# An eight-core chain of four image layers: outputs of an even and an odd head share 32 rows, key constants in three semaphores, the MLP's first parts by token tile

## The chip, the cores and the metric

The kernel runs on the 8 cores of one Trainium2 chip. Each core works on one of the 8 images, with the same program and its own data, and no core talks to another. The metric is the device time of the slowest core, in microseconds. Engines are named as in the profile: PE (TensorE, matrix products), PEld (its weight loads), DVE (VectorE), ACT (ScalarE), POOL (GpSimd), SP (SyncE, which issues most DMAs).

## The reference

The input is 8 images of 16x16 tokens with 192 channels. Four layers follow each other; all arithmetic is in 32-bit floats.

```
L0, L3 (attention and MLP, 12 heads of 16, windows of 14x14):
  y = layernorm(x);  pad the image to 28x28, cut it into 4 windows of 196 tokens
  q, k, v = y @ qkv_w + qkv_b
  attn = softmax(q*hd**-0.5 @ k.T + rel_h[q] + rel_w[q])
  x  = x + merge(attn @ v) @ proj_w + proj_b
  x  = x + gelu(layernorm(x) @ mlp_w1 + mlp_b1) @ mlp_w2 + mlp_b2      # 192 -> 768 -> 192
L1: x = x + swish-like gate(layernorm(x) @ W1 + b1) @ W2 + b2          # 192 -> 12 -> 192
L2: x = x + irfft2(softshrink(block-diagonal complex MLP(rfft2(x))))
```

## The kernel before

A core holds its image as `x_res`, two tiles of 128 tokens with the channels along the row. Everything is placed by hand: each engine has one program, and semaphores (`wait_ge`, `then_inc`) order them. The order on an engine is the order in which its functions are called: for L0 and L3 `front_*`, `attention_*`, `mlp_*`.

Front: two tiles are normalised, turned (`transposes_pe`) and saved as `xnT`, then multiplied into queries, keys and values. `k_pair` holds the keys of every head pair in three slots, beside constants (`key_onehot`) that SP loads once, into six places, for both blocks. L528 computes the first scores.

Attention: 16 units, two to a call of `scores`. Twelve are full windows, one head each; units 8, 9, 12 and 13 hold the queries of the three border windows. For each unit PE makes the scores (L528, L545), DVE the maximum (L760), ACT the exponentials (L921), PE turns them (L565), and ACT or DVE saves them as `probsT` (L374). A unit's turned probabilities, times `v_win` with 32 columns for each head (16 of values, 16 of ones), give 32 rows of an output: four heads fill the 128 rows, so the 12 heads take three output tiles ("quads"): L590 full windows, L605 borders, L617 corners. The reciprocals of the sums are laid out by head on POOL (`widen_pool`), turned on PE (L581, `turn_inverse`), copied by ACT (L804) and multiplied in by DVE (L811, `oT`). The projection (L625) then takes three products for each token tile. The values of the border windows are copied by DVE (L912), between its work on the queries (L724).

MLP (`mlp_pe`, `mlp_act`, `mlp_dve`): DVE adds the projection (L862), takes the moments, ACT the root (L227), DVE normalises (L246), PE turns (L256), ACT and DVE save (L263, L269), ACT loads the table of Gelu (L199). Then six hidden tiles f: PE makes two products of 256 columns each (L698), ACT applies Gelu (L943), and PE multiplies each into the two output banks (L691, 192 columns, one for each token tile), two tiles later. Products by an idle operand (L189, `keep_warm`) fill PE's waits. Each product of 32-bit floats shows as two weight loads and two matmul rows, each transpose as one.

## Time and profile before

| | |
|---|---|
| Time, median of 2 runs | 132.8 us (126.01 and 139.58) |
| The profiled execution: time, span | 125.9 us, 124.1 us (core 1; cores from 123.4 to 124.1) |
| PE, PEld busy | 115.0 us, 93.6 us |
| ACT, DVE, POOL busy | 74.4 us, 69.6 us, 39.8 us |
| Chain that ended last: PE, DVE, ACT | 64%, 12%, 8% |
| First scores, both blocks | 16.3 us and 83.3 us |
| First addition of the projection, both blocks | 41.26 us and 108.31 us |

The span runs from a core's first to its last instruction; the device time lies 1.8 us above it. The two runs lie far apart, and the profiled execution agrees with the one of 126.01 us; what is worked out from its rows is set against its 125.9 us. A PE that is busy in the page is not at its peak, since matmuls overlap; the rows of its weight loads show its pace.

### The profile page before, as it was taken

The numbers are of one execution on the slowest core, as the hardware profiler recorded it, in microseconds if no ns is written. First come the engines' busy times: TensorE is split into PE (matmuls) and PEld (weight loads), VectorE is DVE, ScalarE is ACT, GpSimd is POOL, SyncE is SP. The second block draws the span as 40 slices with busy tenths as digits, with TensorE's granted clock in tenths as the row PEclk, the third lists the DMA queues.
The fourth block names the chain that finished last, engine by engine and source line by source line (L and its number), as shares of the span: only waits on it lengthen the run. The fifth ranks groups of instructions, "written<-read, shape, count | busy, mean of one in ns | idle before, by whom it ended". The sixth has DMA issues, their size and how long they took to land.

```text
span 124.1 us, 3404 instructions; the slowest of 8 cores (123.4 to 124.1 us)
## 1 busy us (share of the span) xinstructions
PE 115.0 (93%) x1324; PEld 93.6 (75%) x1324; DVE 69.6 (56%) x190; ACT 74.4 (60%) x232; POOL 39.8 (32%) x106
## 2 busy tenths in 40 slices
PE   6988879899999989998999999999979999999992
PEld 6876767567668879994778998898747677878981
DVE  5837347988783760067502582537897977382001
ACT  4386258699892574352636018829699986538330
POOL 8699712117230078017500003560024351000000
DMA  3627589200048871269400000000000000000001
GB/s 90 115 45 147 121 207 222 67 5 0 5 82 117 210 169 32 38 133 210 141 0 0 5 0 0 0 5 3 0 3 5 0 5 0 5 0 0 0 0 63
DMA packets 6691, 6.99 MB, mean 56 GB/s; under 512 B 722, under 2 KB 5714, under 8 KB 6676
## 3 DMA queue, kind: packets, MB, share of 16 engines
q1 hardware_dynamic: 6532, 6.69, 24.9%
q8 instruction: 10, 0.16, 0.5%
q10 hardware_dynamic: 144, 0.10, 0.2%
q14 instruction: 5, 0.04, 0.1%
HBM read 6.59 MB, written 0.20 MB: 55 GB/s over the span
## 4 chain that ended last, share of the span: by engine, by line
PE 64%; DVE 12%; ACT 8%; SPq 6%; DMA 4%; issue 4%; POOL 1%; ACTq 0%; DVEq 0%
PE ps L698 9%; PE ps L565 6%; SPq L194 6%; PE ps L691 6%; ACT probs L921 5%; PE ps L528 5%; PE ps L503 5%; PE ps L189 4%; DMA k_pair<-in_key_onehot 4%; PE ps L590 4%; PE ps L625 2%; PE ps L454 2%; PE ps L545 2%; DVE L_ln_stats L220 2%; PE ps L1090 2%
## 5 line engine op out<-in xcount | busy, mean ns | idle before, releaser
L921 ACT ACTIVATE probs<-ps,neg_max 112x196 f32<-112x196 f32 (+1 forms) x64 | 26.6, 448 | 3.0 <-DVE neg_max L760 3.0
L189 PE MATMUL ps<-idle_operand 128*128 128x128 f32 x130 | 18.8, 293 | 1.0 <-DVE idle_operand L1245 1.0
L760 DVE TENSOR_REDUCE neg_max<-ps 112x2 f32<-112x392 f32 (+1 forms) x32 | 16.7, 557 | 3.5 <-PE ps L528 2.9
L189 PEld LDWEIGHTS ps<-idle_operand 128*128 128x128 f32 x130 | 17.4, 207 | 1.7 <-DVE idle_operand L1245 1.0
L565 PE MATMUL ps<-constants_and_vectors,probs 112*98 112x112 f32 (+1 forms) x128 | 17.0, 268 | 1.5 <-DVE probsT L374 1.0
L565 PEld LDWEIGHTS ps<-constants_and_vectors,probs 112*98 112x98 f32 (+1 forms) x128 | 12.1, 127 | 6.2 <-issue 3.5
L921 ACT ACTIVATION_READ_ACCUMULATOR probs<-ps,neg_max 112x1 f32 (+1 forms) x64 | 14.7, 229 | 0.0
L199 ACT ACT_TABLE_LOAD x9 | 11.5, 1283 | 1.3 <-PEq L1325 1.1
L698 PE MATMUL ps<-xnT,L_w 96*128 96x256 f32 x48 | 11.9, 383 | 0.2
L528 PE MATMUL ps<-k_pair,q_pair 64*112 64x196 f32 x96 | 10.5, 344 | 1.2 <-DMA k_pair<-in_key_onehot 1.2
L876 DVE TENSOR_TENSOR x_res<-x_res,ps 128x192 f32<-128x192 f32 x4 | 1.4, 354 | 17.0 <-PE ps L691 17.0
L374 DVE COPY probsT<-ps 98x448 f32<-98x448 f32 (+1 forms) x16 | 9.9, 631 | 1.5 <-PE ps L565 1.5
L374 ACT COPY probsT<-ps 98x448 f32<-98x448 f32 (+1 forms) x16 | 8.7, 554 | 2.6 <-PE ps L565 2.5
L528 PEld LDWEIGHTS ps<-k_pair,q_pair 64*112 64x112 f32 x96 | 7.4, 172 | 3.7 <-issue 2.4
L943 ACT ACTIVATE hT<-ps,constants_and_vectors 128x256 f32<-128x256 f32 x12 | 5.7, 472 | 7.4 <-PE ps L698 7.4
L698 PEld LDWEIGHTS ps<-xnT,L_w 96*128 96x128 f32 x48 | 8.8, 190 | 1.4 <-ACT xnT L263 0.6
L691 PE MATMUL ps<-L_w,hT 128*128 128x192 f32 x48 | 9.5, 330 | 0.0
L765 POOL TENSOR_SCALAR probs<-probs,border_inv 128x196 f32<-128x196 f32 x8 | 7.2, 902 | 6.4 <-DVE border_inv L770 6.4
L691 PEld LDWEIGHTS ps<-L_w,hT 128*128 128x128 f32 x48 | 8.2, 190 | 0.8 <-ACT hT L943 0.4
L386 POOL COPY k_pair<-constants_and_vectors 32x1176 f32<-32x1176 f32 (+1 forms) x8 | 7.3, 918 | 2.1 <-DVE x_n L246 1.7
L724 DVE SCALAR_TENSOR_TENSOR q_pair<-ps,constants_and_vectors,q_pair 128x256 f32<-128x256 f32 x12 | 5.4, 479 | 4.5 <-PE ps L503 4.4
L263 ACT ACTIVATE xnT<-ps,constants_and_vectors 96x128 f32<-96x128 f32 x10 | 4.3, 453 | 5.7 <-PE ps L256 5.6
(113 smaller groups left out, 190.2 us busy)
## 6 DMA issues: line engine op xcount, KB each, us to landing
L_w<-in_L_conv_mlp_w SPq DMA_DIRECT2D x4, 576.0 KB, 8.3
k_pair<-in_key_onehot SPq DMA_DIRECT2D x6, 98.0 KB, 3.0
L_w_proj<-in_L_proj SPq DMA_DIRECT2D x2, 288.0 KB, 5.6
L_rel_pos<-in_L_rel_pos SPq DMA_DIRECT2D x16, 24.5 KB, 2.3
L_w_qkv<-in_L_qkv SPq DMA_DIRECT2D x2, 192.0 KB
vectors_along_channels<-in_along SPq DMA_DIRECT2D x1, 384.0 KB, 6.8
L_w_qkv<-in_L_qkv SPq DMA_DIRECT2D x2, 144.0 KB, 2.9
dft<-in_dft SPq DMA_DIRECT2D x1, 288.0 KB, 7.5
```

Source lines behind the costliest of these rows:

```text
L189: nc.tensor.matmul(ps[:, bank, 0:128], idle[:, :], idle[:, :], start=True, stop=True)
L194: queue.dma_start(dst, src).then_inc(done, 16)
L199: nc.scalar.activation(unused[:, n:n + 1], epsilon[:, 0:1], function)
L374: copy(probsT[:, u, 0:cols], PT[u][:, 0:cols]).then_inc(pt_saved[by_vector(u)], 1)
L386: nc.gpsimd.tensor_copy(k_pair[rows, slots, 1:WINDOWS, :].rearrange("c s w k -> c s (w k)"), k_bias[rows, 0:n].rearrange("c (s o) -> c s o ...
L528: mm = nc.tensor.matmul(S[bank][0:QHALF, t, :], q_pair[rows, par, slot, QHALF * t:QHALF * t + QHALF], k_pair[rows, slot, 0, :], start=True ...
L565: mm = nc.tensor.transpose(PT[u][:, at:at + q], probs[0:q, u % RING, t, HALF * k:HALF * k + HALF], start[0:q, 0:q])
L691: return nc.tensor.matmul(ps[:, Y_BANKS[t], 0:C], hT[:, f, 128 * t:128 * t + 128], w2[:, f, :], start=f == 0, stop=f == FT - 1)
L698: mm = nc.tensor.matmul(ps[:, H_BANKS[f % 3], 0:TOK], w1[:, k, 128 * f:128 * f + 128], xnT[0:CH, k, :], start=k == 0, stop=k == 1)
L760: nc.vector.tensor_reduce(neg_max[0:rows, u % RING, :], S[s_bank(u)][0:rows, :, :], AXX, ALU.max, negate=True).then_inc(max_done, 1)
L765: op(probs[:, u % RING, t, :], probs[:, u % RING, t, :], border_inv[:, u % RING, t:t + 1], None, ALU.mult).then_inc(border_ready[t], 1)
L921: ex = nc.scalar.activation(probs[0:rows, u % RING, t, :], S[s_bank(u)][0:rows, t, :], ACT.Exp, bias=neg_max[0:rows, u % RING, t:t + 1], a ...
```

## The change

- Output tiles: two instead of three. Heads of a pair (one even, one odd) share 32 rows: in `v_win` the even head's values stand in columns 0 to 15, the odd head's in 16 to 31, and zeros beside them, so both accumulate into the same rows. The first tile sums heads 0 to 7 (two groups of four, L590's successor twice), the second holds heads 8 to 11 with ones in the free columns, which carry the projection's bias. The output products stay as many; inverse turns, copies to `inverse_image`, multiplications into `oT` and projection products go from three to two for each block. The turn of the second tile stands ahead of its products instead of behind them.
- The key constants' six loads, in the same order, count on three semaphores, one for each slot. The first scores wait for slot 0, the next for slot 2, the pair (0, 1) for slot 1.
- The border windows' values are copied by ACT, after unit 3's exponentials, instead of by DVE.
- The MLP's first two hidden tiles are computed by token tile (`STEPS`): tiles 0 and 1 of token tile 0 (128 columns), then the second token tile is turned, then hidden tiles 0 and 1 of token tile 1, then the other four over 256 columns. The second tile's 1/root goes from ACT and DVE to DVE and POOL. Gelu's table is loaded before the first save. `keep_warm` ahead of the turn has 5 products instead of 7.

```diff
-QUAD_HEADS = [(0, 4, 2, 6), (1, 5, 3, 7), (8, 10, 9, 11)]
-BORDER_UNITS = [(8, 9), (8, 9), (12, 13)]
+OUT_HEADS = [((0, 4, 2, 6), (1, 5, 3, 7)), ((8, 10, 9, 11),)]
+BORDER_UNITS = [(8, 9), (12, 13)]
...
+STEPS = [(0, (0,)), (1, (0,)), (0, (1,)), (1, (1,))] + [(f, (0, 1)) for f in range(2, FT)]
...
+        v_parts = v_win[:, :, :, :].rearrange("k n (a e) (c d) -> k n a (e c) d", e=2, d=HD)
+        values, beside = v_parts[:, :, :, 0:4:3, :], v_parts[:, :, :, 1:3, :]
...
                     pe.wait_ge(k_placed, 4)
-                    pe.wait_ge(kv_loaded, 16 * len(kv_loads))
+                    pe.wait_ge(kv_loaded[0], 32)
+                if pair == 1:
+                    pe.wait_ge(kv_loaded[2], 32)
+                if pair == PAIRS.index(("full", 0, 1)):
+                    pe.wait_ge(kv_loaded[1], 32)
...
-                outputs_full(pe, 0)
+                outputs_full(pe, 0, 0)
                 scores(pe, 5)
                 pair_transposes(pe, 3)
-                turn_inverse(pe, 0)
                 scores(pe, 6)
                 pair_transposes(pe, 4)
-
+                outputs_full(pe, 0, 1)
                 pe.wait_ge(q_ready, len(Q_ORDER))
-                outputs_full(pe, 1)
-                turn_inverse(pe, 1)
+                turn_inverse(pe, 0)
                 scores(pe, 7)
                 pair_transposes(pe, 5)
+                outputs_border(pe, 0, 1)
+                transposes(pe, 12)
                 pe.wait_ge(inv_copied, 1)
-                outputs_border(pe, 0).then_inc(pv_done, 1)
-                transposes(pe, 12)
-                pe.wait_ge(inv_copied, 2)
-                outputs_border(pe, 1).then_inc(pv_done, 1)
+                outputs_border(pe, 0, 2).then_inc(pv_done, 1)
                 transposes(pe, 13)
                 pair_transposes(pe, 7)
                 outputs_corner(pe).then_inc(corner_done, 1)
+                turn_inverse(pe, 1)
+                for w in (1, 2):
+                    outputs_border(pe, 1, w)
+                outputs_full(pe, 1, 0).then_inc(pv_done, 1)
+                pe.wait_ge(proj_loaded, 16 * len(proj_loads))
                 pe.wait_ge(o_saved, 1)
-                outputs_border(pe, 2)
-                outputs_full(pe, 2).then_inc(pv_done, 1)
-                turn_inverse(pe, 2)
-                pe.wait_ge(proj_loaded, 16 * len(proj_loads))
-                for quad in range(2):
-                    pe.wait_ge(o_saved, quad + 1)
-                    projection(pe, 0, [quad])
+                projection(pe, 0, 0)
                 pe.wait_ge(corner_saved, 1)
-                projection(pe, 1, range(1))
+                projection(pe, 1, 0)
...
-                pe.wait_ge(o_saved, QUADS)
-                projection(pe, 0, [QUADS - 1]).then_inc(proj_done, 1)
-                projection(pe, 1, [QUADS - 2])
+                pe.wait_ge(o_saved, OUTS)
+                projection(pe, 0, 1).then_inc(proj_done, 1)
                 pe.wait_ge(corner_saved, 2)
-                projection(pe, 1, [QUADS - 1]).then_inc(proj_done, 1)
-                keep_warm(7, IDLE_BANKS[0])
-                for t in range(TILES):
-                    N2.transposes_pe(pe, t)
+                projection(pe, 1, 1).then_inc(proj_done, 1)
+                keep_warm(5, IDLE_BANKS[0])
+                N2.transposes_pe(pe, 0)
...
+                for step, (f, tiles) in enumerate(STEPS):
+                    if step == 2:
+                        N2.wait_saved(pe, 1)
+                    if step >= 3:
+                        pe.wait_ge(h_saved, step - 2)
+                    n = 128 * len(tiles)
                     for k in range(2):
-                        mm = nc.tensor.matmul(ps[:, H_BANKS[f % 3], 0:TOK], w1[:, k, 128 * f:128 * f + 128],
-                                              xnT[0:CH, k, :], start=k == 0, stop=k == 1)
+                        mm = nc.tensor.matmul(ps[:, H_BANKS[step % 3], 0:n], w1[:, k, 128 * f:128 * f + 128],
+                                              xnT[0:CH, k, 128 * tiles[0]:128 * tiles[0] + n], start=k == 0, stop=k == 1)
                     mm.then_inc(h_product, 1)
-                    if f >= 2:
-                        pe.wait_ge(h_saved, f - 1)
-                        for t in range(TILES):
-                            if f < FT - 1:
-                                second_product(f - 2, t)
+                    if step == 1:
+                        N2.transposes_pe(pe, 1)
+                    if 2 <= step < len(STEPS) - 1:
+                        pe.wait_ge(h_saved, step - 1)
+                        for t in STEPS[step - 2][1]:
+                            second_product(STEPS[step - 2][0], t)
...
                 save_pt(nc.vector.tensor_copy, dve, UNITS - 4)
+                invert_dve(dve, 1)
                 save_outputs_dve(dve, 0)
-                save_outputs_dve(dve, 1)
...
+                attention_added(0)
+                dve.wait_ge(attn_added, 1)
+                N2.moments_dve(dve, 0)
+                attention_added(1)
+                N2.rstd_dve(dve, 0)
+                N2.normalise_dve(dve, 0)
+                dve.wait_ge(attn_added, 2)
+                N2.moments_dve(dve, 1)
+                N2.shifted_dve(dve, 1)
+                N2.save_dve(dve, [0])
+                N2.normalise_dve(dve, 1)
+                N2.save_dve(dve, [1])
...
+                    if u == 3:
+                        border_values_act(act)
                     if u >= 3 and u % 2:
                         save_pt(nc.scalar.copy, act, u - 3 if u < UNITS - 1 else u - 2)
-                    if u == 11:
+                    if u == 13:
                         copy_inverse_act(act, 0)
-                    if u == 13:
-                        copy_inverse_act(act, 1)
                 save_pt(nc.scalar.copy, act, UNITS - 2)
-                copy_inverse_act(act, 2)
...
             def mlp_act(act):
-                N2.save_act(act)
                 load_table(ACT.Gelu, 3 if first else 9)
-                for f in range(FT):
-                    act.wait_ge(h_product, f + 1)
-                    nc.scalar.activation(hT[:, f, :], ps[:, H_BANKS[f % 3], 0:TOK], ACT.Gelu, bias=b1[:, f:f + 1]
-                                         ).then_inc(h_saved, 1)
+                N2.save_act(act, [0])
+                for step, (f, tiles) in enumerate(STEPS):
+                    n = 128 * len(tiles)
+                    act.wait_ge(h_product, step + 1)
+                    nc.scalar.activation(hT[:, f, 128 * tiles[0]:128 * tiles[0] + n], ps[:, H_BANKS[step % 3], 0:n],
+                                         ACT.Gelu, bias=b1[:, f:f + 1]).then_inc(h_saved, 1)
+                    if step == 1:
+                        N2.save_act(act, [1])
...
```

First place: DVE behind the first four maxima; `v_win` are the border values. Before, DVE:

```order
L760 TENSOR_REDUCE neg_max<-ps 112x2 x4
L724 SCALAR_TENSOR_TENSOR q_pair<-ps,constants_and_vectors,q_pair 128x256 x2
L912 COPY v_win<-ps 28x12x16 x2
L912 COPY v_win<-ps 4x12x16
L724 SCALAR_TENSOR_TENSOR q_pair<-ps,constants_and_vectors,q_pair 128x256 x2
L760 TENSOR_REDUCE neg_max<-ps 112x2 x2
```

Now, DVE:

```order
L732 SCALAR_TENSOR_TENSOR q_pair<-ps,constants_and_vectors,q_pair 128x256 x2
L768 TENSOR_REDUCE neg_max<-ps 112x2 x4
L732 SCALAR_TENSOR_TENSOR q_pair<-ps,constants_and_vectors,q_pair 128x256 x4
L768 TENSOR_REDUCE neg_max<-ps 112x2 x2
L377 COPY probsT<-ps 98x448
```

The three copies left DVE. On ACT they now stand between the exponentials of unit 3 and the first save:

```order
L740 ACTIVATE q_pair<-qT,constants_and_vectors 128x256 x2
L929 ACTIVATE probs,sums<-ps,neg_max 112x196 x8
L920 COPY v_win<-ps 28x6x2x16 x2
L920 COPY v_win<-ps 4x6x2x16
L377 COPY probsT<-ps 98x448
L929 ACTIVATE probs,sums<-ps,neg_max 112x196 x4
```

Second place: PE at the end of the first block's attention, from the corner outputs to the projection. Before, PE:

```order
L617 MATMUL ps<-probsT,v_win 32x4 x24
L605 MATMUL ps<-probsT,v_win 32x14x2 x8
L605 MATMUL ps<-probsT,v_win 32x32 x8
L590 MATMUL ps<-probsT,v_win 32x14x14 x8
L581 MATMUL ps<-constants_and_vectors,inverse_by_head_columns 128x112 x2
L625 MATMUL ps<-L_w_proj,oT 128x192 x6
```

Now, PE:

```order
L627 MATMUL ps<-probsT,v_win 32x4 x24
L588 MATMUL ps<-constants_and_vectors,inverse_by_head_columns 128x112 x2
L613 MATMUL ps<-probsT,v_win 32x14x2 x8
L613 MATMUL ps<-probsT,v_win 32x32 x8
L598 MATMUL ps<-probsT,v_win 32x14x14 x8
L636 MATMUL ps<-L_w_proj,oT 128x192 x4
```

The turn of the inverses moved from behind the last full products to ahead of the border products, and the projection has 4 products instead of 6.

Third place: PE from the turn of the second normalisation into the MLP. Before, PE:

```order
L256 MATMUL ps<-constants_and_vectors,x_n 96x128 x4
L189 MATMUL ps<-idle_operand 128x128 x2
L698 MATMUL ps<-xnT,L_w 128x256 x6
L691 MATMUL ps<-L_w,hT 128x192 x2
L698 MATMUL ps<-xnT,L_w 128x256 x2
L691 MATMUL ps<-L_w,hT 128x192 x2
```

Now, PE:

```order
L259 MATMUL ps<-constants_and_vectors,x_n 96x128 x2
L192 MATMUL ps<-idle_operand 128x128 x2
L705 MATMUL ps<-xnT,L_w 128x128 x4
L259 MATMUL ps<-constants_and_vectors,x_n 96x128 x2
L705 MATMUL ps<-xnT,L_w 128x128 x2
L695 MATMUL ps<-L_w,hT 128x192
L705 MATMUL ps<-xnT,L_w 128x128 x2
L695 MATMUL ps<-L_w,hT 128x192
L705 MATMUL ps<-xnT,L_w 128x256 x2
L695 MATMUL ps<-L_w,hT 128x192
```

Four products of 128 columns come before the turn of the second token tile and four behind it. ACT in the same place, from the first root, before:

```order
L227 ACTIVATE L_ln_std<-L_ln_moments,epsilon 128x1 x2
L263 ACTIVATE xnT<-ps,constants_and_vectors 96x128 x2
L199 ACT_TABLE_LOAD
L199 ACTIVATE unused<-epsilon 128x1
L943 ACTIVATE hT<-ps,constants_and_vectors 128x256 x6
```

Now, ACT:

```order
L230 ACTIVATE L_ln_std<-L_ln_moments,epsilon 128x1
L202 ACT_TABLE_LOAD
L202 ACTIVATE unused<-epsilon 128x1
L266 ACTIVATE xnT<-ps,constants_and_vectors 96x128
L952 ACTIVATE hT<-ps,constants_and_vectors 128x128 x2
L266 ACTIVATE xnT<-ps,constants_and_vectors 96x128
L952 ACTIVATE hT<-ps,constants_and_vectors 128x128 x2
L952 ACTIVATE hT<-ps,constants_and_vectors 128x256 x4
```

The table load passed the first save, and the second save stands behind two Gelus.

## Rows read from the trace of the kernel before

**Rows 1.** The page: its first line and the shares of the chain by engine.

```profile
span 124.1 us, 3404 instructions; the slowest of 8 cores (123.4 to 124.1 us)
...
PE 64%; DVE 12%; ACT 8%; SPq 6%; DMA 4%; issue 4%; POOL 1%; ACTq 0%; DVEq 0%
```

**Rows 2.** Timeline, core 1: start us, us, engine, line, op, out<-in; first scores, first and second block.

```profile
16.29 1.30 PEld L528 LDWEIGHTS ps<-k_pair,q_pair 64*112 64x112 f32 x16 [1.45 <-issue]
...
83.33 1.30 PEld L528 LDWEIGHTS ps<-k_pair,q_pair 64*112 64x112 f32 x16 [0.31 <-issue]
```

**Rows 3.** Core 6: its span, and its first scores in the timeline.

```profile
core 6: 123.8 us, clock 1.000
...
16.00 1.30 PEld L528 LDWEIGHTS ps<-k_pair,q_pair 64*112 64x112 f32 x16 [0.94 <-issue]
```

**Rows 4.** Core 1's issues of the key constants, and how long such a load takes to land.

```profile
9.06 2.76 SPq L194 DMA_DIRECT2D k_pair<-in_key_onehot  x6
...
DMA to landing us min/median/max: 2.6/3.0/4.8
```

**Rows 5.** Timeline, core 1: border values, first saves; a small copy on ACT.

```profile
20.73 1.11 DVE L912 COPY v_win<-ps 28x192 f32<-28x192 f32 x3 [0.32 <-PE ps L489]
...
21.00 0.24 ACT L921 ACTIVATION_READ_ACCUMULATOR probs<-ps,neg_max 112x1 f32 x1
...
22.07 0.53 ACT L374 COPY probsT<-ps 98x448 f32<-98x448 f32 x1 [0.82 <-PE ps L565]
...
23.25 0.42 ACT L921 ACTIVATE probs<-ps,neg_max 112x196 f32<-112x196 f32 x1 [0.65 <-DVE neg_max L760]
...
34.49 0.33 ACT L804 COPY inverse_image<-ps 128x196 f32<-128x196 f32 x1
```

**Rows 6.** Timeline, core 1: one early turn of inverses, and the first block's tail.

```profile
29.23 0.24 PEld L581 LDWEIGHTS ps<-constants_and_vectors,inverse_by_head_columns 112*128 112x128 f32 x2
...
38.48 0.87 PE L590 MATMUL ps<-probsT,v_win 98*32 98x196 f32 x16
...
39.27 0.20 PEld L581 LDWEIGHTS ps<-constants_and_vectors,inverse_by_head_columns 112*128 112x128 f32 x2 [0.31 <-issue]
...
40.15 0.42 DVE L811 TENSOR_TENSOR oT<-ps,inverse_image 128x256 f32<-128x256 f32 x1 [1.46 <-ACT inverse_image L804]
...
41.26 0.35 DVE L862 TENSOR_TENSOR x_res<-x_res,ps 128x192 f32<-128x192 f32 x1 [0.48 <-PE ps L625]
```

**Rows 7.** Timeline, core 1: second normalisation and the first hidden products.

```profile
42.26 0.29 ACT L227 ACTIVATE L_ln_std<-L_ln_moments,epsilon 128x1 f32<-128x1 f32 x1 [0.70 <-DVE L_ln_moments L222]
...
44.05 0.94 ACT L263 ACTIVATE xnT<-ps,constants_and_vectors 96x128 f32<-96x128 f32 x2 [0.65 <-PE ps L256]
...
45.01 1.28 ACT L199 ACT_TABLE_LOAD   x1
...
45.05 2.02 PEld L698 LDWEIGHTS ps<-xnT,L_w 96*128 96x128 f32 x10 [0.29 <-ACT xnT L263]
...
46.41 0.46 ACT L943 ACTIVATE hT<-ps,constants_and_vectors 128x256 f32<-128x256 f32 x1
```

**Rows 8.** The chain in order of time: one root of a variance on GpSimd.

```profile
55.97 0.63 POOL L_ln_rstd L241
```

**Rows 9.** Timeline, core 1: paces of weight loads, and a hidden tile on ScalarE.

```profile
41.55 1.69 PEld L189 LDWEIGHTS ps<-idle_operand 128*128 128x128 f32 x14
...
48.23 0.79 PEld L698 LDWEIGHTS ps<-xnT,L_w 96*128 96x128 f32 x4
...
49.05 0.73 PEld L691 LDWEIGHTS ps<-L_w,hT 128*128 128x128 f32 x4
...
49.46 0.47 ACT L943 ACTIVATE hT<-ps,constants_and_vectors 128x256 f32<-128x256 f32 x1 [1.04 <-PE ps L698]
```

**Rows 10.** Stages: us, busy us of PE, PEld, DVE, ACT, POOL, granted clock, DMA share, GB/s.

```profile
41.30:45.10 3.80, 3.48 (x27) 2.85 (x25) 3.48 (x13) 1.84 (x7) 1.02 (x1) 1.00 1.00 228
...
45.10:53.70 8.60, 8.60 (x44) 7.76 (x45) 0.43 (x3) 4.85 (x10) 4.03 (x7) 1.00 0.23 48
```

226 lines of the change are left out of this document (110 added, 116 removed).

## The prediction

> **What bounds the kernel now.** I read the page first: its span and, more telling, the chain that ended last. PE has 64% of it, DVE 12% and ACT 8% [rows 1]. So the span is mostly PE's queue of products, cut by hand-overs in which another engine ends last. The busy shares say little here, so I then went through the timeline around each edit and asked at each place who ends last. Three kinds of places matter. The first scores of block L0 start after PE's weight loads stood idle for 1.45 us, where the same scores of block L3 show 0.31 [rows 2]. In the attention, ACT and DVE hand unit 4 its maximum late [rows 5]. And from the addition of the projection to the MLP, PE waits for a chain of small steps on DVE and ACT, after which it runs without a gap: its loads are busy 7.76 of 8.60 us [rows 10].
>
> **Key constants.** Slots 0 and 2 are the first four of six loads. All six issues take 2.76 us from 9.06, and a load lands 2.6 to 4.8 us after its issue [rows 4]; the fourth is issued by about 10.5 and so lands by 15.3 at the worst, by 13.5 at the median. The first scores could then start at 16.29 - (1.45 - 0.31) = 15.15. On core 1 the gain is 1.14 us, its span 124.1 would become 122.96. But the slowest core counts, and the cores do not wait equally: core 6 waits 0.94 and can give back only 0.63, so its 123.8 becomes 123.17 [rows 3]. It would then be the slowest; the other six come out below it in the same way. The gain is 124.1 - 123.17 = 0.93 us, once, since the loads are made for L0 only. Bounds: 0.6 and 1.15.
>
> **Border values, from DVE to ACT.** Three copies of 1.11 us in all stand on DVE ahead of the last two queries and the next maxima. ACT ends unit 3's exponentials at 21.00 + 0.24 = 21.24, waits 0.82 us for the transposes, saves at 22.07, and waits 0.65 us more for the maximum, until 23.25 [rows 5]. Without the copies DVE would be ready 1.11 us earlier, at 22.14. The copies now stand in ACT's first wait. No row shows such a copy on ACT; the nearest is L804's, the same operation with 196 columns, 0.33 us [rows 5]. Three take 0.99, from 21.24 to 22.23, and the save of 0.53 ends at 22.76: a gain of 0.49. The operations overlap a little when nothing is waited for (the save could begin at 22.07 if they do, which gives 0.65). I take 0.6. With the 0.45 us of L263 for each copy (0.94 us for two with a short wait between [rows 7]) it would be 0.12; the other end is 1.11, DVE's own. Queued behind the copies on ACT are the save and all later exponentials. PE's first full outputs wait for the copies too, but stand 4 us later. In both blocks: -1.2 us.
>
> **Two output tiles.** The output products stay as many, with zeros in half of the columns. What goes: one turn of inverses inside the stretch in which PE ends last. Its loads took 0.24 us [rows 6]; with the gap around it between 0.1 and 0.4 us, I take 0.24. Also one copy on ACT, one multiplication and one reciprocal on DVE, which had slack there; and two projection products, of which one stood behind the last wait on PE, but not ahead of the addition of token tile 0. These are at nothing while PE waits for DVE's `oT`. At the tail the last inverse turn moves ahead of the border products. Before, the full products end at 38.48 + 0.87 = 39.35, then come the turn, ACT's copy, and the multiplication at 40.15 [rows 6]. Now the turn (0.31 of gap, 0.20 of loads, about 0.1 to the next) delays the full products to 39.95, and the multiplication follows at 40.0. That is 0.15 us; if the turn finds no gap, 0.45. In both blocks: -0.5 and -0.3 us.
>
> **The MLP by token tile.** I count from the addition of token tile 0, at 41.26 [rows 6]. The root of tile 0 ends at 42.55, that is 1.29 [rows 7]. Before, the hidden products start at 45.05, at 3.79. Now Gelu's table is loaded at 1.29, ahead of the save; from the start of such a load to the next real operation 46.41 - 45.01 = 1.40 us pass [rows 7]. The save of 0.45 us then runs from 2.69, and PE starts at 3.2, 0.6 us earlier than before. Its turned input was there at 44.05, or 2.79, in the kernel before [rows 7], with the moments of tile 1 ahead of it on DVE; these now stand behind, which makes it 0.4 us earlier, so the table load is the last to end.
>
> Then the account turns. The eight weight loads of the first four small products take 8 x 1.69/14 = 0.97 us, at the pace of the idle products, which have 128 columns too [rows 9]. At 4.2 the second token tile is turned. Its normalisation is ready by then: it needs its moments, 0.63 us on POOL [rows 8] and the DVE operation, and has more than 2 us for them. But its save on ACT stands behind the Gelu of step 1. A step's loads end 0.44 us before its Gelu starts (48.23 + 0.79 and 49.46), about 0.1 less with half the columns, so that Gelu starts at 4.5. It takes 0.40 (0.47 for 256 columns [rows 9]), the save 0.45: PE begins step 2 at 5.35. It has stood idle for almost 1 us, behind a wait for both token tiles that the kernel before had passed at 3.79.
>
> From 5.35 PE's queue is full: four small products 0.97, four hidden tiles of 0.82 (48.23 to 49.05) 3.28, six second products of 0.36 (0.73 for two) 2.16 [rows 9]. It ends at 11.76. Before, the same point was at 3.79 + 6 x 0.82 + 6 x 0.36 = 10.87. The tail behind it (the last Gelu, the last products) is the same. So the MLP **loses** 0.9 us in each block: +1.8 us. Of this the head start gives 0.6; the idle time, the second turn in PE's queue and the loads of the small products (0.12 against half of 0.205) take it back. Bounds 0.7 to 1.1. The Trainium skill, ScalarE: Activation LUTs, section "What ACT_TABLE_LOAD costs", gives 1283 ns for the load and a drain of about 1380 ns with every switch. The trace agrees with the first (1.28 us) and not with the second: the next operation comes 1.40 us after the start. By the page each save would come 1.26 us later and the sum would be 127.3 us.
>
> **The sum.** -0.93 - 1.2 - 0.5 - 0.3 + 1.8 = -1.1 us. The profiled execution took 125.9 us, which agrees with the lower of the two runs (126.01) and not with the median of 132.8. I predict 124.8 us, 0.9% faster; that is within the 2% which a measurement of this kernel can tell from no change.
>
> **Rivals.**
> 1. The MLP is no loss. If the second tile's save were ready when PE has done its four small products, the idle 1 us in each block would go, and the sum is 124.8 - 2.0 = 122.8, 2.5% faster. For it: DVE and POOL are ready by 4.2. Against it: ACT's order, in which two Gelus come first. It also covers smaller gains that meet. 0.18.
> 2. ACT takes over in the attention: the copies of border values cost 0.45 each. Then only 0.12 instead of 0.6 is gained in each block: 125.8. ACT has hardly a wait in the rest of the attention, so nothing is given back later. 0.07.
> 3. The table load now follows ACT's root at once, where before it stood behind the saves. If in this place it took twice its row, 1.28 us more in each block, the save would end that much later: 124.8 + 2.6 = 127.4, 1.2% slower. Against it is the same load in the row, which also follows an operation at once. 0.03. The Trainium skill's drain, named above, would act in this way.
> 4. Slower than before by PE's clock. The granted clock is 1.00 in both stretches [rows 10]. Now PE's loads between the addition and step 2 are busy some 3.1 of 5.4 us (58%) where before they were 2.85 of 3.80 (75%). If the clock fell to 1.2 GHz there, each 2 us of low clock cost 1 us. The kernel is slower than before once the low stretches of both blocks exceed 2.2 us together, and one such stretch over a whole MLP (6.4 us of loads) gives 131. 0.04.
> 5. That the first scores go on waiting, since a core's fourth load lands late: 125.7. The median landing leaves 1.7 us. It is within the 2%: 0.03.
>
> **Chances and range.** The forecast has 0.65. With its bounds it spans 123.2 to 126.2; the case of the MLP without loss reaches down to 122.8 and a little below. So 122.7 to 126.2 holds 8 in 10. Faster by over 2% (below 123.4): rival 1 and the lowest part of the forecast, 0.24. Slower by over 2% (above 128.4): most of rival 4, 0.04. Within: 0.72.
>
> **What would show it.** Key constants: the idle time ahead of the first scores of L0 falls to about 0.3 us on all cores. Border values: three copies on ACT with no wait behind them, and exponentials of unit 4 about 0.6 us sooner after the first scores than the 6.96 us of before (23.25 - 16.29) [rows 2, 5]. Tail: the time from the first scores to the addition falls by 1.0 us from 24.97 (41.26 - 16.29). MLP: the hidden products start 3.2 us after the addition, PE idles ahead of the third step, and the last stretch ends 0.9 us later. I am wrong if PE starts step 2 before 4.8, or if the clock leaves 1.00.

## The result: 124.84 us, and a number that hides two opposite errors

The changed kernel takes 124.84 us at the median (124.64 to 127.31, 11 executions), the kernel before 127.23 us (126.01 to 139.58, 10 executions); the ratio is 0.9858, with a 95% interval of 0.9816 to 0.99. That is 1.4% faster, within the 2%. The forecast of 124.8 us met the number. It did so with a difference of 1.1 us from 125.9, where the medians differ by 2.4 us, the ratio stands for 1.8, and the two profiled executions differ by 0.4 (125.9 and 125.47). The medians take in the slow executions, in which some cores ran at a lower granted clock; the ratios leave them out. The runs below say why the differences disagree.

First the page of the profile after, as in [rows 1]: its first line, and the shares of the chain by engine and by line. Then the spans of two cores.

```profile
span 123.7 us, 3392 instructions; the slowest of 8 cores (121.8 to 123.7 us)
...
PE 61%; ACT 13%; DMA 7%; SPq 6%; DVE 6%; issue 3%; POOL 1%; ACTq 0%; POOLq 0%
PE ps L705 9%; PE ps L572 7%; DMA vectors_along_channels<-in_along 7%; SPq L197 6%; PE ps L695 6%; ACT probs L929 5%; PE ps L535 5%; PE ps L192 4%; PE ps L598 4%; PE ps L506 3%; PE ps L457 2%; PE ps L552 2%; ACT L202 2%; PE ps L636 2%; PE p
```

```profile
core 0: 121.9 us, clock 1.000
...
core 2: 123.7 us, clock 0.999
```

The others are at 121.8 to 122.4. Two things stand out. Seven cores gained 1.3 to 2.1 us against their own spans before (123.4 to 124.1), and core 2 gained 0.1. And the chain of core 2, the slowest, names a transfer, `vectors_along_channels`, with 7%.

**An undisturbed core.** Timeline of core 0 after (start us, us, engine, line, op; idle time in brackets): first scores, border values, the additions behind attention and MLP, and the second block's first scores.

```profile
15.15 1.30 PEld L535 LDWEIGHTS ps<-k_pair,q_pair 64*112 64x112 f32 x16 [0.31 <-issue]
15.73 1.21 POOL L398 COPY v_win<-vectors_along_channels 98x192 f32<-98x192 f32 x4 [0.72 <-DMA vectors_along_channels<-in_along]
19.96 0.96 ACT L920 COPY v_win<-ps 28x192 f32<-28x192 f32 x3
20.94 0.53 ACT L377 COPY probsT<-ps 98x448 f32<-98x448 f32 x1
21.37 0.43 ACT L929 ACTIVATE probs<-ps,neg_max 112x196 f32<-112x196 f32 x1
...
39.06 0.35 DVE L863 TENSOR_TENSOR x_res<-x_res,ps 128x192 f32<-128x192 f32 x1 [0.52 <-PE ps L636]
...
52.00 0.35 DVE L884 TENSOR_TENSOR x_res<-x_res,ps 128x192 f32<-128x192 f32 x1 [7.37 <-PE ps L695]
...
81.67 1.30 PEld L535 LDWEIGHTS ps<-k_pair,q_pair 64*112 64x112 f32 x16 [0.30 <-issue]
```

The wait ahead of the first scores is gone: 0.31 us idle, at 15.15 against 16.29 [rows 2]. Unit 4's exponentials start 6.22 us behind the first scores instead of 6.96. From first scores to addition is 23.91 us, 1.06 less than the 24.97 of [rows 2, 6]. From that addition to the one that ends the MLP is 12.94; in the kernel before, core 1:

```profile
53.65 0.35 DVE L876 TENSOR_TENSOR x_res<-x_res,ps 128x192 f32<-128x192 f32 x1 [8.17 <-PE ps L691]
```

53.65 - 41.26 = 12.39 us. So the MLP lost 0.55 us. These two distances, the **attention** (first L535 to first L863) and the **MLP** (first L863 to first L884), serve as the scale for the experiments: in every kernel the MLP's is the same within 0.03 us in both blocks and on all cores, the attention's within 0.25 us but for the cores that the table names. What lies between the blocks is 29.7 us in every kernel.

**The slowest core.** The same stretch on core 2:

```profile
20.22 1.21 POOL L398 COPY v_win<-vectors_along_channels 98x192 f32<-98x192 f32 x4 [5.35 <-DMA vectors_along_channels<-in_along]
21.51 0.98 ACT L920 COPY v_win<-ps 28x192 f32<-28x192 f32 x3 [1.41 <-POOL v_win L398]
22.94 0.43 ACT L929 ACTIVATE probs<-ps,neg_max 112x196 f32<-112x196 f32 x1
```

And its chain, at the place where the transfer stands:

```profile
12.01 8.09 DMA vectors_along_channels<-in_along
```

POOL fills the border windows of the values with their bias before real rows are copied over it. The bias comes in a 96 KB load that SP issues behind the key constants. It landed 3.6 us after its issue on core 0 and 8.1 us on core 2, so that ACT, with the three copies now in its queue ahead of a save and all further exponentials, stood for 1.41 us. First scores start at 15.15 on both cores, but unit 4's exponentials 22.94 - 21.37 = 1.57 us later than on core 0, and the span is 1.7 us longer. The prediction said that the copies stand in ACT's first wait; it never asked when their own input comes.

**The MLP** on core 0, for [rows 7] and [rows 9]:

```profile
40.38 1.28 ACT L202 ACT_TABLE_LOAD   x1
...
41.78 0.44 ACT L266 ACTIVATE xnT<-ps,constants_and_vectors 96x128 f32<-96x128 f32 x1
42.27 0.97 PEld L705 LDWEIGHTS ps<-xnT,L_w 96*128 96x128 f32 x8 [0.57 <-ACT xnT L266]
...
43.02 0.81 ACT L952 ACTIVATE hT<-ps,constants_and_vectors 128x128 f32<-128x128 f32 x2 [0.80 <-PE ps L705]
43.16 0.24 PEld L259 LDWEIGHTS ps<-constants_and_vectors,x_n 128*96 128x96 f32 x2
...
43.69 0.41 DVE L272 TENSOR_SCALAR xnT<-ps,constants_and_vectors 96x128 f32<-96x128 f32 x1 [0.98 <-PE ps L259]
43.73 0.44 ACT L266 ACTIVATE xnT<-ps,constants_and_vectors 96x128 f32<-96x128 f32 x1
44.23 0.52 PEld L705 LDWEIGHTS ps<-xnT,L_w 96*128 96x128 f32 x4 [0.83 <-ACT xnT L266]
...
45.72 0.78 PEld L705 LDWEIGHTS ps<-xnT,L_w 96*128 96x128 f32 x4
...
50.43 0.73 PEld L695 LDWEIGHTS ps<-L_w,hT 128*128 128x128 f32 x4
```

PE starts 3.21 us behind the addition (predicted 3.2), begins step 2 at 5.17 (5.35) after 0.83 us of idle time, and its last products at 11.37 (11.76). The stages for [rows 10] (columns as there) keep the granted clock at 1.00:

```profile
39.06:42.27 3.21, 2.27 (x18) 1.89 (x16) 2.60 (x10) 2.13 (x4) 0.54 (x1) 1.00 0.55 157
42.27:50.43 8.16, 7.57 (x46) 6.92 (x46) 1.32 (x4) 3.23 (x8) 5.08 (x8) 1.00 0.08 16
```

### The profile page after: what moved, and what is told of

It reads as the page before. It is cut to its first block, busy times and chain, and to the rows that moved or that the text cites. A ratio compares the mean times of both kernels' runs of the same rounds, so it can differ in the third digit from the quotient of the medians.

```text
span 123.7 us, 3392 instructions; the slowest of 8 cores (121.8 to 123.7 us)
## 1 busy us (share of the span) xinstructions
PE 112.9 (91%) x1320; PEld 91.9 (74%) x1320; DVE 67.4 (54%) x180; ACT 75.6 (61%) x238; POOL 39.6 (32%) x105
## 4 chain that ended last, share of the span: by engine, by line
PE 61%; ACT 13%; DMA 7%; SPq 6%; DVE 6%; issue 3%; POOL 1%; ACTq 0%; POOLq 0%
PE ps L705 9%; PE ps L572 7%; DMA vectors_along_channels<-in_along 7%; SPq L197 6%; PE ps L695 6%; ACT probs L929 5%; PE ps L535 5%; PE ps L192 4%; PE ps L598 4%; PE ps L506 3%; PE ps L457 2%; PE ps L552 2%; ACT L202 2%; PE ps L636 2%; PE ps L1101 2%
## 5 line engine op out<-in xcount | busy, mean ns | idle before, releaser
L192 PE MATMUL ps<-idle_operand 128*128 128x128 f32 x122 | 17.8, 294 | 1.0 <-DVE idle_operand L1260 1.0
L192 PEld LDWEIGHTS ps<-idle_operand 128*128 128x128 f32 x122 | 16.4, 207 | 1.7 <-DVE idle_operand L1260 1.0
L929 ACT ACTIVATION_READ_ACCUMULATOR probs<-ps,neg_max 112x1 f32 (+1 forms) x64 | 15.2, 237 | 0.0
L705 PE MATMUL ps<-xnT,L_w 96*128 96x128 f32 (+1 forms) x64 | 13.1, 332 | 1.9 <-ACT xnT L266 1.9
L952 ACT ACTIVATE hT<-ps,constants_and_vectors 128x128 f32<-128x128 f32 (+1 forms) x16 | 6.7, 420 | 10.8 <-PE ps L705 10.6
L705 PEld LDWEIGHTS ps<-xnT,L_w 96*128 96x128 f32 x64 | 10.0, 190 | 3.2 <-ACT xnT L266 2.8
L202 ACT ACT_TABLE_LOAD x9 | 11.5, 1283 | 1.3 <-PEq L1341 1.1
L535 PE MATMUL ps<-k_pair,q_pair 64*112 64x196 f32 x96 | 10.5, 344 | 0.0
L695 PE MATMUL ps<-L_w,hT 128*128 128x192 f32 x48 | 10.1, 330 | 0.0
L884 DVE TENSOR_TENSOR x_res<-x_res,ps 128x192 f32<-128x192 f32 x4 | 1.4, 354 | 15.4 <-PE ps L695 15.4
L535 PEld LDWEIGHTS ps<-k_pair,q_pair 64*112 64x112 f32 x96 | 7.4, 172 | 2.4 <-issue 1.5
L244 POOL TENSOR_TENSOR L_ln_rstd<-L_ln_std,exponent 128x1 f32<-128x1 f32 x4 | 2.3, 580 | 18.6 <-DVE L_ln_std L239 18.6
```

What stands on the lines that cost most here:

```text
L192: nc.tensor.matmul(ps[:, bank, 0:128], idle[:, :], idle[:, :], start=True, stop=True)
L202: nc.scalar.activation(unused[:, n:n + 1], epsilon[:, 0:1], function)
L535: mm = nc.tensor.matmul(S[bank][0:QHALF, t, :], q_pair[rows, par, slot, QHALF * t:QHALF * t + QHALF], k_pair[rows, slot, 0, :], start=True ...
L695: return nc.tensor.matmul(ps[:, Y_BANKS[t], 0:C], hT[:, f, 128 * t:128 * t + 128], w2[:, f, :], start=f == 0, stop=f == FT - 1, skip_group ...
L705: mm = nc.tensor.matmul(ps[:, H_BANKS[step % 3], 0:n], w1[:, k, 128 * f:128 * f + 128], xnT[0:CH, k, 128 * tiles[0]:128 * tiles[0] + n], s ...
L929: ex = nc.scalar.activation(probs[0:rows, u % RING, t, :], S[s_bank(u)][0:rows, t, :], ACT.Exp, bias=neg_max[0:rows, u % RING, t:t + 1], a ...
```

## Experiments

Twelve kernels ran, each against the kernel before on the same chip. Times are medians of six or more executions, ratios are against the kernel before. The distances are those defined above, in us, from each kernel's profiled execution (start of the rows named, all cores).

Kernels 1 to 4 ran on one chip, 5 to 8 on a second, 9 to 12 on a third. The kernel before took 127.40, 126.78 and 127.33 us beside them, and the median span of its cores was 123.8, 124.1 and 124.1 us. So a difference of two times from different chips, as every one below between kernel 3 and a kernel from 5 on, can be off by some 0.3 us; the distances of attention and MLP do not differ between the chips.

| kernel | us | ratio, 95% | first scores | attention | MLP |
|---|---|---|---|---|---|
| before | 127.23 | 1 | 15.5 to 16.3 | 25.0 | 12.4 |
| after | 124.84 | 0.9858 (0.9816 to 0.99) | 14.9 to 15.4 | 23.9; core 1 24.3, core 2 25.5 | 12.94 |
| 1 MLP of before | 124.22 | 0.9774 (0.9703 to 0.9845) | 15.0 to 15.3 | 23.9; core 4 25.2 | 12.4 |
| 2 bias ahead of slot 1 | 124.25 | 0.9789 (0.9731 to 0.9847) | 15.1 to 15.4 | 23.9 | 12.94 |
| 3 weights wait for bias | 124.03 | 0.9783 (0.9728 to 0.9839) | 15.0 to 15.4 | 23.9 | 12.94 |
| 4 border values on DVE | 127.44 | 0.9949 (0.9896 to 1.0002) | 15.0 to 15.4 | 24.6; core 1 25.1, core 3 26.0 | 12.94 |
| 5 before, weights wait | 125.96 | 0.9943 (0.9923 to 0.9964) | 15.7 to 16.3 | 25.0 | 12.4 |
| 6 = 3 + border on DVE | 125.86 | 0.994 (0.9917 to 0.9962) | 15.3 to 15.7 | 24.6 | 12.94 |
| 7 = 3 + one key wait | 125.25 | 0.9888 (0.9867 to 0.9909) | 15.3 to 16.5 | 23.9 | 12.94 |
| 8 = 3 + three tiles | 125.77 | 0.9938 (0.991 to 0.9965) | 15.2 to 15.5; core 4 16.4 | 24.2 | 12.94 |
| 9 = 3 + MLP of before | 123.55 | 0.9711 (0.9672 to 0.975) | 15.2 to 16.0 | 23.9 | 12.4 |
| 10 = 3 + earlier turn | 123.68 | 0.9737 (0.9683 to 0.9792) | 15.3 to 16.0 | 23.9 | 12.5 |
| 11 = 10 + save, then table | 124.18 | 0.9763 (0.9722 to 0.9803) | 15.3 to 15.8; core 1 17.6 | 23.9 | 12.8 |
| 12 = 9 + table, then saves | 124.55 | 0.9782 (0.9735 to 0.9829) | 15.3 to 16.1; core 1 17.4 | 23.9 | 13.0 |

**1. The MLP of before in the changed kernel.**

```
-                load_table(ACT.Gelu, 3 if first else 9)
-                N2.save_act(act, [0])
...
+                N2.save_act(act)
+                load_table(ACT.Gelu, 3 if first else 9)
+                for f in range(FT):
```

> This kernel is the changed one with the MLP of the kernel before: both token tiles are normalised, turned and saved before the first hidden product, every hidden product takes 256 tokens, the Gelu table is loaded behind the saves. Theory A (from the two traces: the last addition of an MLP comes 12.94 us behind the attention's addition in the changed kernel and 12.39 before): 0.55 us less per block, so 1.1 us less in all, about 123.7 for 124.8, on every core. Theory B (the prediction as recorded: 0.9 per block): 1.8 us less, about 123.0. Theory C (the token-tile order is a gain and what the traces show is one execution's chance): the time rises by some 0.5 us or stays.

The MLP's distance went to 12.4 in both blocks, and the spans of all cores but core 4 to 120.7 to 121.3: theory A, 0.55 us per block on each core. By the medians only 0.6 us came back, since in most executions one to three cores were again some 1 to 1.5 us behind the others; in the profiled one it was core 4, with 5.2 us of POOL waiting for the bias.

**2 and 3. The load of the bias.** Once issued two transfers earlier, once with the weights held back until it has landed.

```
+                    if slot == 1:
+                        sp.dma_start(along[:, 0:1, :], ...).then_inc(along_loaded[0], 16)
```

```
                 sp.dma_start(along[:, 0:1, :], ...).then_inc(along_loaded[0], 16)
+                sp.wait_ge(along_loaded[0], 16)
                 load(A0, "proj")
```

> This kernel is the changed one with the 96 KB load of the first vectors along the channels (which holds the values' bias) issued ahead of slot 1's two key constants instead of behind them. Theory A (in the slowest core of the changed kernel this load landed 8.1 us after its issue, and the border values copied by ScalarE stood waiting for it 1.41 us): it lands before 16 us on every core, the wait is gone, the slowest core is as the others, 122.0 to 122.4 for 123.7 of span, so about 123.6 us in all. Theory B (the landing is late because the queue shares its engines with the 2 MB of weights behind it, whatever stands one place ahead): it lands at 18 to 20 us still on some core and the time stays at 124.8. Theory C (the wait is nothing, the slowest core is slow for another reason): landing early, time as it was. If slot 1's constants come too late for it, the third pair's scores show a wait for them.

> This kernel is the changed one with SyncE waiting, behind its issue of the first vectors along the channels, until that load has landed, and only then issuing the projection's and the MLP's weights. Theory A (the late landing, 3.6 us on one core and 8.1 on another, comes of the weights issued behind it, which share the DMA engines): it lands 3 to 4 us after its issue on every core, before 16.5, and the slowest core falls by about 1.2 us, to 123.6 in all; the weights, wanted at 38 us only, come in time. Theory B (it is late because of what is ahead of it or because of other cores' traffic): landing and time stay, 124.8.

Issued earlier, the load took 4.6 to 6.5 us and POOL's fill began at 15.6 to 17.7: not before 16 on every core, as theory A had it, but early enough to end ahead of the copies at 19.9. With the weights behind it held back it took 3.8 to 4.9 us on the eight cores, against 3.6 to 8.1; theory A had 3 to 4. Both bring every core to 121.9 to 122.3 and the time down by 0.6 and 0.8 us, less than the 1.2 that theory A took from one execution's slowest core. Core 4 of the third kernel:

```profile
11.99 0.42 SPq L1172 DMA_DIRECT2D vectors_along_channels<-in_along  x1
...
16.70 1.21 POOL L398 COPY v_win<-vectors_along_channels 98x192 f32<-98x192 f32 x4 [1.85 <-DMA vectors_along_channels<-in_along]
...
19.92 0.97 ACT L920 COPY v_win<-ps 28x192 f32<-28x192 f32 x3
```

The other profiles agree. In the nine kernels in which the weights wait (3 and 5 to 12) the load took 3.5 to 5.8 us on all 72 cores; in the four in which they do not and the load keeps its place (before, after, 1, 4) it took up to 6.8, 8.1, 7.8 and 7.5. So the longest landings come of the 1.3 MB of weights issued behind it, and the wait for the bias is what made the slowest core slow. What spreads the landings between 3.5 and 5.8 us no run shows.

**4. Border values back on DVE.**

```
+                border_values_dve(dve)
...
-                    if u == 3:
-                        border_values_act(act)
```

> This kernel is the changed one with the border values copied by VectorE among its maxima, as in the kernel before, and not by ScalarE behind its fourth unit of exponentials. The prediction as recorded (0.6 us gained per block by the move): 1.2 us slower on cores that do not wait for the bias, about 126.0. Theory A (trace of after: first scores to addition is 1.06 us shorter per block with all edits of the attention together, of which this is the largest): 0.6 to 0.8 per block, but the slowest core, which in the changed kernel waits 1.4 us on ScalarE for the bias, loses less, so 0.3 to 1.2 in all. Theory B (the move is a loss because ScalarE's wait for the bias holds the exponentials): the time falls by up to 0.5 us.

The undisturbed cores lost 0.73 us per block, as theory A says; by the ratios (0.9949 for 0.9858) the kernel lost 1.2 us, the upper end of theory A. The median lies 2.6 us above the changed kernel's; half of the twelve executions had a slowest core of 126.1 to 129.2 us with a granted clock of 0.96 to 0.99, and no profile shows one of them. Core 3 of the profiled execution, and below it core 0:

```profile
19.51 1.20 POOL L398 COPY v_win<-vectors_along_channels 98x192 f32<-98x192 f32 x4 [4.80 <-DMA vectors_along_channels<-in_along]
20.82 1.11 DVE L923 COPY v_win<-ps 28x192 f32<-28x192 f32 x3 [1.64 <-POOL v_win L398]
...
23.34 0.42 ACT L932 ACTIVATE probs<-ps,neg_max 112x196 f32<-112x196 f32 x1 [1.97 <-DVE neg_max L768]
...
19.71 1.11 DVE L923 COPY v_win<-ps 28x192 f32<-28x192 f32 x3 [0.31 <-PE ps L492]
```

Behind the copies on DVE stand two queries and the maxima of the next unit, and ACT waits for those. This is the order of the kernel before. Its profiled execution happened to show no such wait (DVE's copies there waited 0.32 us, for PE [rows 5]). Undisturbed, DVE's copies begin 4.43 us behind the first scores (15.28 on core 0), ACT's 4.81 (19.96 - 15.15): a bias of the same lateness costs some 0.4 us more on DVE. The kernel before had the same 4.44 us, but its first scores came up to 0.9 us later, so the same landing disturbed it less. With the load landing in time (kernel 6, the same kernel otherwise) no execution of six left 125.76 to 126.15 us. That the longest spans come with the late load as well is likely by this, but not shown.

**5. The kernel before, with weights that wait.** The same line as in 3, in the kernel before.

> This kernel is the one before with a single line added: SyncE waits, behind its issue of the first vectors along the channels, until that load has landed, and only then issues the projection's and the MLP's weights. Theory A (the kernel before is held up by this load too, on the cores where it lands late, since VectorE's copies of the border values wait for the values' bias ahead of its maxima; its undisturbed cores span 123.1 to 124.1): every core spans about 123.7, so about 125.7 us for the 127.2 to 127.4 of before, a gain of 1.5 that the change is not needed for. Theory B (only the changed kernel, where ScalarE waits, is held up): the time stays at 127.3.

Theory A in kind: 125.96 us, and a narrow spread of 125.89 to 126.19 where the kernel before had 126.12 to 128.58 beside it. In size it is half: the late bias cost the kernel before 0.8 us in these executions and not 1.5. With nobody waiting for it the change is worth 125.96 - 124.03 = **1.93 us**. The two times come from two chips, but the distances give the same: 0.9 of first scores, twice 1.06 of attention, less twice 0.55 of MLP.

**6. Border values on DVE, weights waiting.** The edits of 3 and 4 together.

> This kernel is the changed one with the weights waiting for the bias (124.03 us by itself) and the border values copied by VectorE. So it measures what the move of the border values to ScalarE is worth where nobody waits for the bias. Theory A (the same edit without the waiting weights moved the undisturbed cores from 122.0 to 123.5, which is 0.75 per block): 125.5. Theory B (prediction as recorded, 0.6 per block): 125.2. Theory C (most of those 1.5 us were the wait for the bias, on all cores): below 124.7.

1.83 us slower than kernel 3, more than A and B had it: theory C falls. The attention is 24.6 in both blocks against 23.9, which is 0.73 each and 1.5 us of the 1.83. The slowest first scores, 15.7 against 15.4, account for the rest; that part may be the chip's.

**7. One wait for all key constants, weights waiting.**

```
-                    pe.wait_ge(kv_loaded[0], 32)
+                    for loaded in kv_loaded:
+                        pe.wait_ge(loaded, 32)
```

> This kernel is the changed one with the weights waiting for the bias (124.03 us by itself) and the first scores waiting for all six key constants, as in the kernel before, though they still signal by three semaphores. Prediction as recorded: the three semaphores are worth 0.9 us, so 124.9. Rival A (first scores 1.14 us later in the trace of before than of after on the slowest core, but VectorE and ScalarE catch up some of it): 124.3 to 124.7. Rival B (the last of the constants lands by the time the first scores are ready, as it has no weights behind it now): 124.0.

1.22 us slower, 1.1 of it in the front: the slowest core's first scores come at 16.5 instead of 15.4, and attention and MLP do not change. Neither rival holds; nothing is caught up later. On core 1 the constants landed almost in time (0.37 us idle) and the scores started at 15.3.

**8. Three output tiles, weights waiting.** Three tiles of four heads, three inverse turns and three projection products per token tile, as before; the edit puts back the functions of the diff for the outputs and inverses, and begins so:

```
-OUT_HEADS = [((0, 4, 2, 6), (1, 5, 3, 7)), ((8, 10, 9, 11),)]
+QUAD_HEADS = [(0, 4, 2, 6), (1, 5, 3, 7), (8, 10, 9, 11)]
...
-            INVERSE_AT = ((7, TOK), (0, 0))
+            INVERSE_AT = ((5, TOK), (7, TOK), (0, 0))
```

> This kernel is the changed one with the weights waiting for the bias (124.03 us by itself) and the outputs in three tiles of four heads again, each head with its own 32 rows, and three inverse turns, as before; the key constants' semaphores, the border values on ScalarE and the MLP by token tile stay. Prediction as recorded (0.24 for the first inverse turn and 0.15 for the tail, per block): 0.8 us slower, 124.8. Rival (undisturbed cores of the border experiment at 123.5 beside 124.0 before: 0.9 for the key constants less 1.1 lost in the MLP leaves about 0.35 per block for the tiles): 124.7. Rival B (the tiles are hidden by other work): 124.0.

The attention grows by 0.32 us per block, 0.6 us in all. The time grew by 1.74 us. Of the other 1.1 us, about 0.6 lie outside the spans of all cores: the time is 2.4 us above the slowest span at the median of the seven executions, where every other kernel has 1.8, and no row shows why. The rest is in the front, as in the profiled execution's first scores (16.4 on core 4, behind a load of QKV weights), and in the chip. So the time of this kernel alone would give the tiles too much, and the attention's distance is what counts. What the 0.32 are can be read. Core 1 of kernel 3, then core 1 of this kernel, which runs 0.24 us behind from the first scores on:

```profile
26.51 0.75 PEld L572 LDWEIGHTS ps<-constants_and_vectors,probs 112*98 112x98 f32 x8 [0.25 <-ACT probs L929]
...
28.14 0.61 DVE L377 COPY probsT<-ps 98x448 f32<-98x448 f32 x1
28.23 0.39 PEld L572 LDWEIGHTS ps<-constants_and_vectors,probs 128*98 128x98 f32 x4 [0.33 <-issue]
28.87 0.39 PEld L572 LDWEIGHTS ps<-constants_and_vectors,probs 128*98 128x98 f32 x4 [0.24 <-issue]
29.44 0.49 PEld L598 LDWEIGHTS ps<-probsT,v_win 98*32 98x32 f32 x16 [0.18 <-issue]
...
36.88 0.87 PE L598 MATMUL ps<-probsT,v_win 98*32 98x196 f32 x16
37.81 0.42 DVE L818 TENSOR_TENSOR oT<-ps,inverse_image 128x256 f32<-128x256 f32 x1 [1.14 <-PE ps L598]
```

```profile
26.75 0.75 PEld L570 LDWEIGHTS ps<-constants_and_vectors,probs 112*98 112x98 f32 x8 [0.24 <-ACT probs L933]
27.46 0.24 PEld L586 LDWEIGHTS ps<-constants_and_vectors,inverse_by_head_columns 112*128 112x128 f32 x2
...
28.38 0.61 DVE L375 COPY probsT<-ps 98x448 f32<-98x448 f32 x1
28.66 0.84 PEld L570 LDWEIGHTS ps<-constants_and_vectors,probs 128*98 128x98 f32 x8 [0.33 <-issue]
29.68 0.49 PEld L595 LDWEIGHTS ps<-probsT,v_win 98*32 98x32 f32 x16 [0.18 <-issue]
...
36.71 0.87 PE L595 MATMUL ps<-probsT,v_win 98*32 98x196 f32 x16
38.38 0.42 DVE L819 TENSOR_TENSOR oT<-ps,inverse_image 128x256 f32<-128x256 f32 x1 [1.46 <-ACT inverse_image L812]
```

The early turn moves the transposes from 0.24 to 0.43 us behind. Then the kernel without it waits 0.24 us in the middle of these transposes (two groups, 28.23 and 28.87), where this one runs through, and at the next output products the distance is 0.24 again (29.44, 29.68). By the program the second group waits for DVE's save of the unit two before it, which frees its place. That save ends at 28.75, 0.12 us ahead of the group, and in this kernel at 28.99, 0.24 us later, like everything on DVE and ACT. (Up to these saves DVE runs without a pause from 26.32 and 26.56, where it had stood for ACT's exponentials.) So DVE and ACT set the pace here, and the early turn costs nothing. At the tail the full products start 0.41 us sooner relative to that shift, and the multiplication comes 0.33 later, since it now ends the chain turn, copy, multiplication.

**9. Weights waiting and the MLP of before.** The edits of 1 and 3 together.

> This kernel is the changed one with both alterations that paid by themselves: SyncE's weights wait for the values' bias, and the MLP is that of the kernel before. Theory A (the terms measured so far add up, since attention, MLP and front stood unchanged in each other's experiments): 124.03 less 2 x 0.55, 122.9 us, with every core's span at 120.7 to 121.3. Theory B (the two gains overlap): 123.2 to 123.6.

123.55 us, ratio 0.9711, the lowest of all (kernel 10's interval overlaps it), though 0.6 us over theory A and within the range of B. Attention and MLP are what A says (23.9, 12.4); the first scores came at up to 16.0, since on core 4 PE waited for the position terms:

```profile
11.05 1.53 PEld L469 LDWEIGHTS ps<-L_rel_pos,qT 128*32 128x32 f32 x64 [1.25 <-DMA L_rel_pos<-in_L_rel_pos]
```

So the two gains do not overlap in attention and MLP; what is missing lies in the front. In the profiles of all four kernels on this chip some core has its first scores at 16.0 or later; of the others whose first scores wait for slot 0 alone, only kernel 8 shows that. Whether it is the chip or chance stays open.

**10. The second token tile turned behind step 0.**

```
-                    if step == 1:
+                    if step == 0:
                         N2.transposes_pe(pe, 1)
...
-                    if step == 1:
+                    if step == 0:
                         N2.save_act(act, [1])
```

> This kernel is the changed one with the weights waiting for the bias (124.03 us by itself), and in the MLP the second token tile is turned behind step 0 instead of step 1, and ScalarE saves it ahead of step 1's Gelu. Theory A (the 0.55 us that the token-tile order loses per block lie mostly in the wait of step 2 for the second tile's saves, 0.83 us in the trace, held up by TensorE's turn behind step 1 and ScalarE's place behind two Gelus): step 2 starts 0.4 earlier, 0.3 to 0.4 per block, 123.2 to 123.4. Theory B (the loss lies in half-width products and Gelus): 124.0.

Theory A by the distance: the MLP takes 12.5 us, 0.45 less than in kernel 3. (The time fell by 0.35 us only, with first scores up to 16.0 on this chip.) On core 0, 39.33 to the row below is 4.72 us, against 5.17:

```profile
44.05 0.52 PEld L705 LDWEIGHTS ps<-xnT,L_w 96*128 96x128 f32 x4 [0.32 <-ACT xnT L266]
```

The idle time was 0.83 and is 0.32 us. Of the loss, then, 0.45 was where the turn and the save stood, and 0.1 is left in the small products.

**11. ScalarE's save of the first tile ahead of the table.**

```
-                load_table(ACT.Gelu, 3 if first else 9)
                 N2.save_act(act, [0])
+                load_table(ACT.Gelu, 3 if first else 9)
```

> This kernel is the one with the second tile turned behind step 0, and beyond that ScalarE saves its half of the first token tile ahead of the Gelu table's load instead of behind it. Theory A (the first tile's turn is done at 41.4 to 41.5 us and ScalarE, busy with the table until 41.76, is the later of the two savers by 0.26): the hidden products start 0.2 to 0.3 earlier, 0.2 per block at most, 0.4 in all. Theory B (the Gelu of step 0 then waits for the table, whose load ends at about 43.3 instead of 41.64, and the second tile's save with it): a loss of 0.2 to 0.4 per block.

Theory B: 12.8 us, 0.3 per block slower than kernel 10. On core 0 the products start at 42.50 - 39.53 = 2.97 behind the addition instead of 3.20, but the table ends at 43.70, the Gelu of step 0 and the second save follow, and step 2 starts at 5.04:

```profile
42.42 1.28 ACT L202 ACT_TABLE_LOAD   x1
42.50 0.52 PEld L705 LDWEIGHTS ps<-xnT,L_w 96*128 96x128 f32 x4 [0.33 <-ACT xnT L266]
...
44.08 0.44 ACT L266 ACTIVATE xnT<-ps,constants_and_vectors 96x128 f32<-96x128 f32 x1
...
44.57 0.52 PEld L705 LDWEIGHTS ps<-xnT,L_w 96*128 96x128 f32 x4 [0.66 <-ACT xnT L266]
```

**12. The MLP of before with the table ahead of both saves.**

```
+                load_table(ACT.Gelu, 3 if first else 9)
                 N2.save_act(act)
-                load_table(ACT.Gelu, 3 if first else 9)
```

> This kernel is the one with the MLP of before and the waiting weights, with the Gelu table loaded ahead of ScalarE's saves of the turned tiles instead of behind them. It measures what the switch of tables costs on the path. Theory A (in that MLP ScalarE stands idle 0.65 us only between the last root and the first save, and the load with the instruction behind it takes 1.28 and 0.20): the saves come 0.85 later per block, 1.5 to 1.7 us in all slower than the same kernel without this edit, so about 124.5. Theory B (VectorE's half of the saves and the Gelus' earlier table make good for it): 0.5 or less per block, under 123.9.

13.0 us against 12.4: 0.6 per block, between the theories. On core 0 the load starts at 42.15, and ACT's first save follows at 43.55, 1.40 us later. Counted from the addition the saves come 0.76 us later than in kernel 1, but stand closer (0.79 us for two instead of 0.94).

## Why the prediction was right in its number and wrong in its steps

- **Key constants, -0.93.** Right. The idle time fell to 0.3 us on all cores; the slowest core's first scores moved from 16.3 to 15.4. Kernel 7 gives 1.2 for the opposite edit.
- **Border values, -1.2.** Right in mechanism, 0.3 too small on undisturbed cores: 0.73 us per block (kernels 4, 6) for the 0.6 taken and the 0.49 counted. The term mis-sized is the time from unit 3's last reading to unit 4's exponentials. It was counted as 0.99 for the copies and 0.53 for the save. On core 0 the reading ends at 20.10, the copies have begun by then, the save starts at 20.94 and the exponentials at 21.37, which is 0.84 and 0.43. Wrong in what it left out: who releases the copies. Their wait for the bias costs the slowest core 1.6 us.
- **The first inverse turn, -0.24 per block.** Wrong: it is worth nothing. The step failed at "inside the stretch in which PE ends last". A wait for DVE's save, which comes no sooner without the turn, stands behind it and swallows it (0.24 us, kernel 8).
- **The tail, -0.15 per block.** Right in mechanism, too small: 0.33. That the two together came out near the 0.39 predicted is luck. The full products were reckoned to be delayed by 0.6 us by the turn and are by 0.41.
- **The MLP, +0.9 per block.** Right in sign and nearly so in both starts (3.21 for 3.2; 5.17 for 5.35), too large: 0.55, below its own bounds of 0.7 to 1.1. Of the 0.35, 0.18 is the start of step 2, and 0.2 the four small products with the second products among them: 1.49 us from 44.23 to 45.72 where 0.97 + 0.72 was reckoned. What bound the second save was PE's turn at 43.16 quite as much as ACT's Gelu: DVE's half of it, which waits for the turn alone, starts at 43.69, ACT's at 43.73.
- **The sum.** By undisturbed cores it is -0.9 - 1.5 - 0.7 + 1.1 = -2.0, and kernels 5 and 3 differ by 1.93. The predicted sum of -1.1 was set against an execution in which no core waited for the bias (125.9; kernel 5 shows 125.96). The changed kernel does wait, for 0.8 us at the median (kernel 3), so it lands at 124.84. An error of 0.9 one way and an omission of 0.8 the other gave 124.8: the number was met by luck.
- **Rivals.** The first, no loss in the MLP, would have needed kernel 10's order and is worth 0.9 us even then, not 2. ACT's copies start 0.32 to 0.33 us behind each other, not 0.45. The table load took 1.28 us and released the next operation after 1.40 at either place (kernels 1 and 12). The Trainium skill, ScalarE: Activation LUTs, section "What ACT_TABLE_LOAD costs", gives about 1283 ns for the load, with which these rows agree, and a drain of about 1380 ns at every switch, which none of them shows. The clock stayed at 1.00 in the MLP, and the first scores' idle time fell to 0.3 us, so that rivals 4 and 5 fall too.

## What to carry to other kernels

When work is moved to an engine's queue, ask of every operand when it is there on the worst core, not on the profiled one: a load of 96 KB that was hidden in the profiled execution of the kernel before cost it 0.8 us at the median, and a wait of one line on the issuing queue, ahead of weights that are wanted 20 us later, was worth as much as the two output tiles. Work taken out of an engine's stretch counts only if no wait follows before the next hand-over. And where an intermediate step is split to start sooner, the second part's place in both queues (the turn on PE, the save on ACT) decides whether the head start survives.
